# One pass of gathers, then one pass of scatters, in the last stage of a graph network kernel

**Trace summary.** One profiled execution on the slowest core, in us unless ns is written; L12 is line 12 of the kernel. 1 busy time (PEld: TensorE's weight loads), 2 busy tenths in 40 slices (PEclk: granted clock), 3 DMA queues, 4 the chain that ended last, 5 costly groups with the idle time before them and its releaser, 6 DMA issues. The chain is left out here.

```text
span 1256.7 us, 25051 instructions
## 1 busy us (share of the span) xinstructions
PE 1028.9 (82%) x5213; PEld 669.5 (53%) x5213; DVE 953.0 (76%) x4339; ACT 688.2 (55%) x1522; POOL 951.9 (76%) x984
## 2 busy tenths in 40 slices
PE   5999999989999999999999106878878877887770
PEld 2555555558878788787787103444434434444330
DVE  3544444437999999999999914888888888887874
ACT  2554545532688888787787623444444444444341
POOL 6777777777777777777777777777777777777777
PEclk9999999989999999999999558888888888888875
DMA  6888787543466666766767443433333333433320
GB/s 172 230 231 222 232 233 211 127 133 108 154 215 209 218 212 212 224 216 221 230 208 234 140 141 82 104 97 104 98 92 98 107 92 93 111 93 92 95 75 29
DMA packets 165370, 194.57 MB, mean 155 GB/s; under 512 B 102462, under 2 KB 111023, under 8 KB 165313
## 3 DMA queue, kind: packets, MB, share of 16 engines
q1 hardware_dynamic: 131213, 149.31, 38.5%
q0 software_dynamic: 31360, 44.13, 14.6%
q10 hardware_dynamic: 2740, 0.60, 0.3%
HBM read 101.21 MB, written 77.56 MB: 142 GB/s over the span
## 5 line engine op out<-in xcount | busy, mean ns | idle before, releaser
L383 POOL DMA_INDIRECT agg_d<-rows,put_at x196 | 196.3, 1002 | 59.7 <-issue 48.4
L419 POOL DMA_INDIRECT out<-x_in,put_at x196 | 192.6, 983 | 59.7 <-issue 56.6
L397 POOL DMA_INDIRECT rows<-agg_d,dst_at x196 | 189.3, 966 | 61.3 <-issue 53.0
L409 POOL DMA_INDIRECT x_in<-agg_d,src_i x196 | 188.0, 959 | 59.7 <-issue 57.9
L374 POOL DMA_INDIRECT rows<-in_x,src_i x196 | 185.4, 946 | 62.4 <-issue 59.4
L656 ACT ACTIVATE x1o<-y,nshift,nscale 128x96 f32<-128x96 f32 x392 | 145.7, 454 | 80.1 <-DVE nshift L907 63.2
L694 ACT ACTIVATE x_in<-yc,cshift,cscale 128x96 f32<-128x96 f32 x196 | 75.5, 455 | 159.8 <-DVE cshift L1032 109.3
L430 PE MATMUL ps<-ident,x_in 128*96 128x128 f32 x588 | 94.5, 303 | 67.0 <-DMA x_in<-agg_d,src_i 66.2
L788 DVE SCALAR_TENSOR_TENSOR ps<-hidden,ps 96x512 f32<-96x512 f32 x49 | 33.9, 692 | 124.8 <-ACT hidden L635 122.4
L564 PE MATMUL ps<-nT,Wvs 96*104 96x512 f32 x98 | 62.2, 720 | 80.7 <-DVE seg L1025 80.7
L662 ACT ACTIVATE oo<-x1o,nscale 128x96 f32<-128x96 f32 x392 | 112.7, 360 | 0.0
(11 more groups left out here) (146 smaller groups left out, 2281.3 us busy)
## 6 DMA issues: line engine op xcount, KB each, us to landing
agg_d<-zeros SPq DMA_DIRECT2D x40, 480.0 KB
x_in<-in_x SPq DMA_DIRECT2D x49, 384.0 KB
agg_in<-agg_d SPq DMA_DIRECT2D x49, 384.0 KB
agg_d<-x1o SPq DMA_DIRECT2D x49, 384.0 KB, 4.3
out<-oo SPq DMA_DIRECT2D x49, 384.0 KB
mask<-cont_d SPq DMA_DIRECT2D x49, 208.0 KB
ein<-rows SPq DMA_DIRECT2D x49, 192.0 KB
mask<-cont_d SPq DMA_DIRECT2D x49, 192.0 KB
```

Of the source, the lines that this page charges most:

```text
L383: pool.indirect_dma_start(agg_d, rows_at(put_at, g, j), rows[:, g * EJ + j, :], None, bounds_check=N - 1, oob_is_err=False).then_inc(agg_a ...
L397: pool.indirect_dma_start(rows[:, g * EJ + j, :], None, x1_d, rows_at(dst_at, g, j)).then_inc(xd_gathered[g % 2][j], 16)
L409: pool.indirect_dma_start(x1s[:, g % XSLOTS, j, :], None, x1_d, rows_at(src_i, g, j)).then_inc(x1s_gathered[g % 2][j], 16)
L419: pool.indirect_dma_start(out, rows_at(put_at, b, j), fin[:, b % XSLOTS, j, :], None, bounds_check=N - 1, oob_is_err=False).then_inc(out_s ...
```

**Starting point.**

- median time of 3 runs: 1262.48 us
- the profiled execution: its own time, its span: 1258.58 us, 1256.7 us
- POOL busy, instructions: 951.9 us (76%), 984
- DVE busy: 953.0 us (76%)
- PE busy: 1028.9 us (82%)
- ACT busy: 688.2 us (55%)
- last stage, 850 to 1000 us: POOL, DVE, PE busy of 150 us: 114.34, 124.14, 118.98 us

**Computes.**

```
src_K, dst_Q = K_h[src], Q_h[dst]           # K_h, Q_h, V_h: x1 times a weight, plus a bias
score = src_K * dst_Q / sqrt(12) * E_h      # E_h: edge_attr_96 times a weight
score = exp(clip(score.sum(-1), -5, 5))     # for each of 8 heads
wV = segment_sum(V_h[src] * score, dst)
Z  = segment_sum(score, dst)
out = layernorm(x1 + wV / (Z + 1e-6))
```

**Patch.** All gathers of `x1[src]` now come first, in one pass, and go into `ahead`, a ring of 20 groups that takes the place of the node stage's five work buffers (groups 0 to 11 of it are free at once, the others once the last stores of the node stage have landed). SyncE copies each group from there to the ring of 4 slots, `x1s`, one group ahead of its use; TensorE waits for that copy. A gather into `ahead` waits, from group 20 on, until the group 20 before it was copied out. ScalarE writes the finished rows back to the group's own place in `rows`, with no wait for an earlier scatter, and the scatters follow in a second pass of their own.

```diff
@@ -43,6 +43,8 @@
 ZJ = 10
 ZSTEPS = -(-N // (P * ZJ))
 XSLOTS = 4
+AHEAD = 20
+AHEAD_FREE = 12
 FAR = 1 << 20
 BANK = 512
 MAGIC = 0x5F3759DF
@@ -129,8 +131,8 @@
         src_r, dst_r, next_r = (tile_rows[:, n].bitcast(I32) for n in range(3))
         src_f, dst_f, same_f, put_f = (tile_rows[:, n] for n in range(3, 7))
         nT = sb("nT", [D + 1, 2, NJ * P])
-        hg, xb, y = (sb(n, [P, 2, NJ * D]) for n in ("hg", "xb", "y"))
-        x1o, oo = sb("x1o", [P, 2, NJ * D]), sb("oo", [P, 2, NJ * D])
+        node_work = sb("node_work", [P, 5, 2, NJ * D])
+        hg, xb, y, x1o, oo = (node_work[:, k, :, :] for k in range(5))
         bn = sb("bn", [P, 2, NJ, 6])
 
 
@@ -148,7 +150,8 @@
         seg = sb("seg", [DH, 2, EROWS])
 
 
-        x1s, fin = (x_in[:, :, k * EJ * D:(k + 1) * EJ * D].rearrange("p s (j f) -> p s j f", j=EJ) for k in range(2))
+        x1s = x_in[:, :, 0:EJ * D].rearrange("p s (j f) -> p s j f", j=EJ)
+        ahead = node_work[:, :, :, :].rearrange("p k s f -> p (k s f)").rearrange("p (r j f) -> p r j f", j=EJ, f=D)
         x1d = sb("x1d", [P, 2, EJ, D])
         ea = sb("ea", [P, 2, EJ, D])
 
@@ -223,6 +226,7 @@
         z_step, hc_made, yc_made = sem("z_step"), sem("hc_made"), sem("yc_made")
         cstats_step, croot_step, cnorm_ready = sem("cstats_step"), sem("croot_step"), sem("cnorm_ready")
         fin_made = sem("fin_made")
+        x1s_loaded = [sem(f"x1s_loaded{s}") for s in range(XSLOTS)]
         out_scattered = [[sem(f"out_scattered{t}_{j}") for j in range(EJ)] for t in range(2)]
 
         edge_weights = [(mW1s[:], mW1), (gW1s[:], gW1), (mW2s[0:D, :], mW2), (gW2c[:], gW2), (uW1a[:], uW1[D:2 * D, :])]
@@ -329,25 +333,25 @@
             sweep(sp, -3, NGROUPS + 6, 9, 10, update_step, XSLOTS)
 
 
-            def attend_step(i, s, inner):
-                if inner or i + 1 < EGROUPS:
-                    if inner or i >= 1:
-                        sp.wait_ge(ops_turned, i * 3)
-                    for j in range(EJ):
-                        sp.wait_ge(xd_gathered[1 - s][j], per_slot(i + 1, 1 - s))
-                    sp.dma_start(x1d[:, 1 - s, :, :], rows[:, bass.DynSlice(i * EJ + EJ, EJ), :]).then_inc(x1d_loaded[1 - s], 16)
-                    if isinstance(i, int) and i + 1 == EFULL:
-                        sp.dma_start(ea[:, 1 - s, 0:ETAIL_J, :], ea96[EFULL * EROWS:TFULL * P, :].rearrange("(j p) f -> p j f", p=P)).then_inc(ea_loaded[1 - s], 16)
-                        sp.dma_start(ea[0:ETAIL_P, 1 - s, ETAIL_J, :], ea96[TFULL * P:E, :]).then_inc(ea_loaded[1 - s], 16)
-                    else:
-                        sp.dma_start(ea[:, 1 - s, :, :], ea96[bass.DynSlice(i * EROWS + EROWS, EROWS), :].rearrange("(j p) f -> p j f", p=P)).then_inc(ea_loaded[1 - s], 16)
-                if inner or i + 1 < EGROUPS:
-                    sp.wait_ge(cont_stored, 48)
-                    if inner or i >= 1:
-                        sp.wait_ge(cscanned, i)
-                    sp.dma_start(mask[:, 1 - s, :], cont_d[:, bass.DynSlice(i * EROWS + EROWS, EROWS)].broadcast_to([DH, EROWS])).then_inc(cmask_loaded[1 - s], 16)
-
-            sweep(sp, -1, EGROUPS - 1, 3, 1, attend_step)
+            for g in range(EGROUPS):
+                s = g % 2
+                if g >= 2:
+                    sp.wait_ge(ops_turned, (g - 1) * 3)
+                for j in range(EJ):
+                    sp.wait_ge(xd_gathered[s][j], per_slot(g, s))
+                sp.dma_start(x1d[:, s, :, :], rows[:, g * EJ:(g + 1) * EJ, :]).then_inc(x1d_loaded[s], 16)
+                for j in range(EJ):
+                    sp.wait_ge(x1s_gathered[s][j], per_slot(g, s))
+                sp.dma_start(x1s[:, g % XSLOTS, :, :], ahead[:, g % AHEAD, :, :]).then_inc(x1s_loaded[g % XSLOTS], 16)
+                if g == EFULL:
+                    sp.dma_start(ea[:, s, 0:ETAIL_J, :], ea96[EFULL * EROWS:TFULL * P, :].rearrange("(j p) f -> p j f", p=P)).then_inc(ea_loaded[s], 16)
+                    sp.dma_start(ea[0:ETAIL_P, s, ETAIL_J, :], ea96[TFULL * P:E, :]).then_inc(ea_loaded[s], 16)
+                else:
+                    sp.dma_start(ea[:, s, :, :], ea96[g * EROWS:(g + 1) * EROWS, :].rearrange("(j p) f -> p j f", p=P)).then_inc(ea_loaded[s], 16)
+                sp.wait_ge(cont_stored, 48)
+                if g >= 2:
+                    sp.wait_ge(cscanned, g - 1)
+                sp.dma_start(mask[:, s, :], cont_d[:, g * EROWS:(g + 1) * EROWS].broadcast_to([DH, EROWS])).then_inc(cmask_loaded[s], 16)
 
             for j in range(EJ):
                 for t in range(2):
@@ -398,26 +402,24 @@
             for s in range(2):
                 pool.wait_ge(x1_stored[s], slot_total(s))
 
-            LAG = 8
-            for g in range(EGROUPS + LAG):
-                if g < EGROUPS:
-                    if g >= XSLOTS:
-                        pool.wait_ge(ops_turned, 3 * (g - XSLOTS + 1))
-                    for j in range(EJ):
-                        if g >= 2:
-                            pool.wait_ge(x1s_gathered[g % 2][j], per_slot(g - 2, g % 2))
-                        pool.indirect_dma_start(x1s[:, g % XSLOTS, j, :], None, x1_d, rows_at(src_i, g, j)).then_inc(x1s_gathered[g % 2][j], 16)
-                b = g - LAG
-                if b == 0:
+            for g in range(EGROUPS):
+                if g == AHEAD_FREE:
                     for s in range(2):
                         pool.wait_ge(out_stored[s], slot_total(s))
-                if b >= 0:
-                    pool.wait_ge(fin_made, b + 1)
-                    for j in range(EJ):
-                        if b >= 2:
-                            pool.wait_ge(out_scattered[b % 2][j], per_slot(b - 2, b % 2))
-                        pool.indirect_dma_start(out, rows_at(put_at, b, j), fin[:, b % XSLOTS, j, :], None,
-                                                bounds_check=N - 1, oob_is_err=False).then_inc(out_scattered[b % 2][j], 16)
+                if g >= AHEAD:
+                    pool.wait_ge(x1s_loaded[(g - AHEAD) % XSLOTS], per_slot4(g - AHEAD, (g - AHEAD) % XSLOTS))
+                for j in range(EJ):
+                    if g >= 2:
+                        pool.wait_ge(x1s_gathered[g % 2][j], per_slot(g - 2, g % 2))
+                    pool.indirect_dma_start(ahead[:, g % AHEAD, j, :], None, x1_d, rows_at(src_i, g, j)).then_inc(x1s_gathered[g % 2][j], 16)
+
+            for g in range(EGROUPS):
+                pool.wait_ge(fin_made, g + 1)
+                for j in range(EJ):
+                    if g >= 2:
+                        pool.wait_ge(out_scattered[g % 2][j], per_slot(g - 2, g % 2))
+                    pool.indirect_dma_start(out, rows_at(put_at, g, j), rows[:, g * EJ + j, :], None,
+                                            bounds_check=N - 1, oob_is_err=False).then_inc(out_scattered[g % 2][j], 16)
 
             for t in range(2):
                 for j in range(EJ):
@@ -570,8 +572,7 @@
                         m = pe.transpose(ps[:, 7, j * DH:(j + 1) * DH], seg[:, 1 - s, j * P:(j + 1) * P], ident[0:DH, 0:DH])
                     m.then_inc(seg_turned, 1)
                 if inner or i + 1 < EGROUPS:
-                    for j in range(EJ):
-                        pe.wait_ge(x1s_gathered[1 - s][j], per_slot(i + 1, 1 - s))
+                    pe.wait_ge(x1s_loaded[(q + 1) % XSLOTS], per_slot4(i + 1, (q + 1) % XSLOTS))
                     pe.wait_ge(x1d_loaded[1 - s], per_slot(i + 1, 1 - s))
                     pe.wait_ge(ea_loaded[1 - s], per_slot(i + 1, 1 - s) + (0 if inner or i + 1 < EFULL else 16))
                     if inner or i >= 0:
@@ -687,11 +688,8 @@
                     act.activation(kS[:, :], ps[0:D, 3, :], ACT.Identity, bias=bks[:, 0:1]).then_inc(k_biased, 1)
                 if inner or i >= 3:
                     act.wait_ge(cnorm_ready, i - 2)
-                    if inner or i >= 7:
-                        for j in range(EJ):
-                            act.wait_ge(out_scattered[1 - s][j], per_slot(i - 7, 1 - s))
                     for j in range(EJ):
-                        o = act.activation(fin[:, (q + 1) % XSLOTS, j, :], yc[:, 1 - s, j, :], ACT.Identity,
+                        o = act.activation(rows[:, bass.DynSlice(i * EJ - 3 * EJ + j, 1), :].rearrange("p a f -> p (a f)"), yc[:, 1 - s, j, :], ACT.Identity,
                                            bias=cshift[:, 1 - s, j:j + 1], scale=cscale[:, 1 - s, j:j + 1])
                     o.then_inc(fin_made, 1)
                 if inner or i + 1 < EGROUPS:
```

**After the run.** Change in run time: +1.4%.

| | before | after |
|---|---|---|
| median time | 1262.58 us (4 runs, 1261.31 to 1263.57) | 1281.2 us (4 runs, 1279.06 to 1282.57) |
| the profiled execution: own time, span | 1258.58, 1256.7 us | 1282.57, 1280.7 us |
| POOL busy, instructions | 951.9 us, 984 | 951.8 us, 984 |
| DVE, PE, ACT busy | 953.0, 1028.9, 688.2 us | 950.1, 1030.1, 691.1 us |

The ratio is 1.0139, with a 95% interval of 1.0124 to 1.0154: 18.6 us slower. No engine's busy time changed by more than 3 us: what grew is idle time.

What follows compares the result with a forecast made beforehand. GpSimd's (POOL's) own stream of gathers and scatters was taken to bound the last stage; slot waits in the gather pass, partly offset by cheaper unmixed instructions, cost 15 us: 1262.5 + 15 = 1277.5, predicted as 1277 us, range 1268 to 1283.

Steps and rivals of the forecast that it cites:

- shorter instructions: GpSimd's gathers and scatters in the last stage: unmixed they may be 2 to 5 us cheaper in all.
- GpSimd's stream bounds the stage: Last stage: 196 gathers and 196 scatters, together 500.0 us, fill it with almost nothing between them but issue time.
- Gathers outrun the computation: Gather pass: 5.0 us a group against 9.5 for the computation, so from group 20 on gathers wait for slots.
- The size of the wait: End of the gather pass: copy of group 28 lands at 1014, gather 48 wants 995, so 19 us late.
- The scatter pass free of waits: Scatter pass: scatters need 251 us and end at 1270; the computation, last rows at 1243, is ahead throughout.
- The rest of the change does nothing: ScalarE without waits for old scatters: no term in the sum; the computation's 9.5 us a group expected to stay.
- The other side: Computation at 8.5 us a group or less, no slot wait, about 1259 us; chance of faster by over 0.2%: 0.07.

**Why the prediction was right, and which term was too small.**

**What happened.** The change made the kernel 18.6 us slower (ratio 1.0139, 1.0124 to 1.0154). The forecast was 15 us, to 1277 us with a range of 1268 to 1283; measured were 1281.2, near the upper end. The cause is the wait of GpSimd's gather pass for slots of the 20-group buffer: 25.0 us of idle time over the usual issue gap, one wait before each of the last six groups. It is shown from both sides. With 24 groups in the buffer the wait is gone and the kernel takes 1256.7 us; with 16 groups the idle time grows by 38.7 us and the kernel takes 1318.2 us. Between the two traces the sum is 25.0 us of wait, less 4.6 us of shorter instructions, plus a stage that starts 3.5 us later (758.7 instead of 755.2 us): 23.9 of the 24.0 us between these executions.

**GpSimd's stream bounds the stage: right.** The 392 indirect DMAs take 1.25 to 1.3 us each and stand end to end in the kernel before, 500.0 us in all. The order was expected to gain nothing of itself but 2 to 5 us of shorter instructions. The traces show 4.6 us (mean gather 959 to 945 ns, mean scatter 983 to 973 ns), and with the wait removed (24 groups) the kernel is 0.5% faster than before. The Trainium skill, DMA: Bandwidth & Descriptors, section SWDGE vs HWDGE vs iDMA, says that DMAs issued from GpSimd have their descriptors computed in software on that engine; the trace agrees in so far as GpSimd is busy for 0.94 to 1.0 us for each of them.

**Gathers outrun the computation: right.** The forecast set gathers of 5.0 us a group against a computation of 9.5 us. In the changed kernel they take 5.0 and 9.5 us (9.5 in the kernel before too). A ring of 20 groups absorbs the difference for 43 groups of 49; then every further group costs the difference. Interleaved with the scatters, GpSimd needs about 10.2 us a group and can't run ahead.

**The size of the wait: too small, 19 us for 25.0.** This is the step that was mis-sized. It said that the copy of group 28, which frees the slot for the last gather group, 48, would be issued when TensorE turns (transposes) group 27, at 1010.5 us as in the kernel before. It was issued at that moment, but the moment was 1020.1: 9.7 us later. Of this, 3.5 us are a later start of the whole stage in the profiled execution, which delays gathers and copies alike. It comes from the pass before, not from the wait; the three other traces with separate passes start at 755.7 to 756.8 us. The remaining 6.2 us count in full. About 3.8 of them are the price of the copy itself, which I had seen coming only as the landing time of the last one: the first group too must be gathered and then copied before TensorE can turn it, 10.35 us after the start of the stage instead of 6.5. (What ended TensorE's wait there was the load of `ea`, which stands right behind the copy in SyncE's queue and so also waits for the gathers.) With the first four groups gathered straight to the place where TensorE reads them, 3.7 us of this came back, the slot waits fell by 3.7 us and the kernel took 1276.4 us. Another 2.8 us are the first group's matmuls at the lower of TensorE's two clock levels (the K product took 2.02 us a pair instead of 1.10); this also occurred with the interleaved kernel when its finished rows were written in place, so it does not need the change. No run took it away, so that it lengthens the wait is worked out and not tested. The two make 6.6 us, of which 0.4 were regained by group 27.

**A part of the wait that no run tested: the order of SyncE's issues.** The copy of group 28 needed only that group 26 had been turned, which was done at 1013.2. But SyncE issues in program order, and ahead of the copy stood the load of the mask of group 27, which waits for VectorE's scan and went out at 1018.93. So the copy was issued up to 6.9 us later than its own conditions asked. Worked out from these rows, as an estimate, about that much of the 25 us would go if the copy stood ahead of the mask. The last transposes of group 26 in the changed kernel, and SyncE's waits before its masks (total us, times, longest):

```profile
1012.11 1.06 PE L432 MATMUL ps<-ident,ea 128*96 128x128 f32 x4
...
SPq L353 <- DVE seg L1023: 328.8, 47, 7.6
```

**The scatter pass free of waits: right.** It took 250.3 us, and the last rows were written at 1246.5, 27.6 us before the scatters of the last group began (1274.1). Most of this margin is the slot wait itself: with a buffer of 24 groups and no slot wait, GpSimd met the computation in this pass and waited 2.2 us.

**The rest of the change does nothing: as assumed.** Writing the finished rows to their own place in the interleaved kernel removed all of ScalarE's 50.3 us of waits for scatters and gave 1262.97 us against 1263.08. ScalarE's waits, off the stream that bounds the stage, were no cost.

**The other side** of the forecast was a computation of 8.5 us a group with the wait for scatters gone. It stayed at 9.5 us (group 5 to group 27 in the changed kernel: 811.67 to 1020.20 us), and TensorE and VectorE wait for each other in nearly every group (TensorE 48 times for VectorE, 90.3 us; VectorE 42 times for TensorE, 56.3 us). The 1259 us named for a kernel without the slot wait is near the 1256.7 us of the 24-group buffer.

**What to carry to other kernels.**

When one engine issues all transfers and is busy from end to end, splitting its mixed stream into a pass of loads and a pass of stores makes the loads run at full pace against a consumer that is slower. Then the buffer's depth sets the result: the producer finishes its last group only when the consumer has reached that group minus the depth. Work it out for the last group before choosing the depth (here 20 groups cost 25 us of waiting in the pass of loads, 24 none, 16 another 38.7), and count the consumer's start, which an extra copy pushes back.

**What the runs showed of the hardware that was not expected.**

**Switching between gathers and scatters costs GpSimd time.** In the timeline of the kernel before, the first two instructions after each switch are longer than the next two:

```profile
1204.14 0.99 POOL L409 DMA_INDIRECT x_in<-agg_d,src_i  x1 [0.30 <-issue]
1205.43 0.97 POOL L409 DMA_INDIRECT x_in<-agg_d,src_i  x1 [0.30 <-DMA out<-x_in,put_at]
1206.70 0.94 POOL L409 DMA_INDIRECT x_in<-agg_d,src_i  x1 [0.30 <-issue]
1207.95 0.94 POOL L409 DMA_INDIRECT x_in<-agg_d,src_i  x1 [0.30 <-issue]
1209.20 1.00 POOL L419 DMA_INDIRECT out<-x_in,put_at  x1 [0.30 <-issue]
1210.51 0.99 POOL L419 DMA_INDIRECT out<-x_in,put_at  x1 [0.30 <-issue]
1211.80 0.97 POOL L419 DMA_INDIRECT out<-x_in,put_at  x1 [0.30 <-issue]
1213.08 0.97 POOL L419 DMA_INDIRECT out<-x_in,put_at  x1 [0.30 <-DMA out<-x_in,put_at]
```

That is 0.08 us after a switch to gathers and 0.05 us after one to scatters, about 5 us over 41 switches to scatters and 40 back, which is about the 4.6 us that the separate passes save. Why it is so, no run tells.

**The rise of TensorE's clock came at different times in executions that start alike.** TensorE had been idle for 66 to 68 us (74 us in the changed kernel), at a granted clock of 0.50 (1.2 GHz). After its first matmul of the stage the clock rose to 1.00 (2.4 GHz) within 3.5 us in the kernel before, but only after some 10 us in the interleaved kernel with the rows written in place, though both start this stage alike. In the changed kernel it rose after about 9 us, which made that one group 2.8 us longer. The Trainium skill, TensorE: Matmul & The Clock Gate, section What's actually happening, says that the gate's window runs freely, so that the point of transition depends on where the first matmul lands; a rise at different times in executions that start alike agrees with that. The Trainium skill puts this variation there at 500 ns either way; here the two rises lie over 6 us apart, and the measurement decides.
